# lin2's bias moved from TensorE's accumulation to GpSimd, together with the first norm's shift

### What does this kernel compute?

```python
def _layer_norm(x, g, b):
    mu = jnp.mean(x, axis=-1, keepdims=True)
    var = jnp.var(x, axis=-1, keepdims=True)
    return (x - mu) * jax.lax.rsqrt(var + LN_EPS) * g + b
...
x = _layer_norm(src + attn_out, ln1_g, ln1_b)
ff = jax.nn.gelu(x @ lin1_w.T + lin1_b, approximate=False) @ lin2_w.T + lin2_b
return _layer_norm(x + ff, ln2_g, ln2_b)
```

### What does the change do?

lin2's bias and the first norm's shift no longer come through a matmul. They are added once into a row vector of the constants at the start, and GpSimd adds this vector to y1 behind the gain, 128x512 at a time, twice for each element. The four `bias_row` matmuls at the end of lin2 are gone; those of the expert part stay. The broadcast constants grow from five rows to six, and a broadcast load of lin2's bias takes the place of a load of the shift.

```diff
-            sp.dma_start(rows_raw[0:4, :], rows).then_inc(s_w, 16)
-            sp.dma_start(shift_raw, shift).then_inc(s_w, 16)
+            sp.dma_start(rows_raw[0:2, :], rows).then_inc(s_w, 16)
+            sp.dma_start(lin2_row, lin2_bias.unsqueeze(0).to_broadcast([P, D])).then_inc(s_w, 16)
...
-            sp.dma_start(gains[:], gb.unsqueeze(0).to_broadcast([P, 5, D])).then_inc(s_w, 16)
+            sp.dma_start(gains[:], gb.unsqueeze(0).to_broadcast([P, 6, D])).then_inc(s_w, 16)
...
-            def from_slot(k, pr, w, n_bias, slot):
+            def from_slot(k, pr, w, slot, bias):
...
-                        mm = pe.matmul(dst, slot(k, a)[:, at], w[:, b, k, :],
-                                       start=(k == 0 and c == 0 and (a, b) == HL[0]), stop=False, skip_group_check=True)
-                    if k == FT - 1:
-                        mm = bias_row(dst, n_bias, stop=(c == 1))
+                        last = k == FT - 1 and c == 1 and (a, b) == HL[-1] and not bias
+                        mm = pe.matmul(dst, slot(k, a)[:, at], w[:, b, k, :], start=(k == 0 and c == 0 and (a, b) == HL[0]),
+                                       stop=last, skip_group_check=True)
+                    if k == FT - 1 and bias:
+                        mm = pe.matmul(dst, sel[:], rows_s[:], start=False, stop=(c == 1), skip_group_check=True)
...
-                    mm = from_slot(k, pr, W2, 0, lin2_slot)
+                    mm = from_slot(k, pr, W2, lin2_slot, False)
...
-                    dve.wait_ge(s_yg, 2 * m + pr + 1)
+                    dve.wait_ge(s_yb, 2 * m + pr + 1)
...
             pool.wait_ge(s_rows, 2)
+
+            pool.tensor_tensor(gains[:, 1, :], gains[:, 1, :], lin2_row, ALU.add).then_inc(s_shift, 1)
...
                     pool.tensor_tensor(at, at, gains[:, 0:1, :].to_broadcast([P, 2, D]), ALU.mult).then_inc(s_yg, 1)
+                    pool.wait_ge(s_yg, 2 * m + pr + 1)
+                    pool.tensor_tensor(at, at, gains[:, 1:2, :].to_broadcast([P, 2, D]), ALU.add).then_inc(s_yb, 1)
```

More of the change, by code:

```diff
@@ L22, in reached, with build @@
         eng.wait_ge(sem, count)
-def build(nc, x, wqk, wv, wo, w1, w2, f1, f2, wr, bqk, bl1, bf1, rows, shift, gb, ln1c, ident_in, masks_in, out):
+def build(nc, x, wqk, wv, wo, w1, w2, f1, f2, wr, bqk, bl1, bf1, lin2_bias, rows, gb, ln1c, ident_in, masks_in, out):
     B, S, D = x.shape
@@ L64, in build @@
         rows_s = sb("rows_s", [P, D], F32R)
-        sel = sb("sel", [P, 2, P], F32R)
-        masks = sb("masks", [P, 3])
-        gains = sb("gains", [P, 5, D])
+        sel = sb("sel", [P, P], F32R)
+        masks = sb("masks", [P, 2])
+        gains = sb("gains", [P, 6, D])
         ident = sb("ident", [P, P])
@@ L83, in build @@
         rows_raw = ares[:, 0, :]
-        shift_raw = ares[0:2, 1, :]
+        lin2_row = ares[:, 1, :]
         rows_hi = xT[:, 0, 0, 0:D]
@@ L137, in build @@
         s_rows = sem("bias_rows_split")
+        s_shift = sem("lin2_bias_added_to_shift")
         s_zero = sem("rows_zeroed")
@@ L178, in build @@
         s_yg = sem("y1_gain_applied")
+        s_yb = sem("y1_shift_and_lin2_bias_added")
         s_wg = sem("w1_gain_applied")
@@ L438, in _ @@
             pe.wait_ge(s_kzero, 2)
-            def bias_row(dst, n, stop):
-                return pe.matmul(dst, sel[:, n, :], rows_s[:], start=False, stop=stop, skip_group_check=True)
             def transposes(bank, src):
@@ L635, in ffn2 @@
                             pe.wait_ge(s_o, 4 * o)
-                        mm = from_slot(k, pr, F2, 1, hs2)
+                        mm = from_slot(k, pr, F2, hs2, True)
                     mm.then_inc(s_n2, 1)
@@ L894, in _ @@
             dve.wait_ge(s_w, 16 * N_LOADS)
-            for n in range(2):
-                dve.tensor_scalar(sel[:, n, :], ident[:], 0.0, masks[:, n + 1:n + 2], ALU.mult, ALU.add)
+            dve.tensor_scalar(sel[:], ident[:], 0.0, masks[:, 1:2], ALU.mult, ALU.add)
             q_cols = x1[:].rearrange("p c d -> p (c d)").rearrange("p (k n) -> p k n", k=KT)[:, :, 0:D]
@@ L900, in _ @@
             dve.tensor_scalar(early[2][0], early[2][0], 1.0 / math.sqrt(S), None, ALU.mult).then_inc(s_scaled, 1)
-            dve.tensor_tensor(rows_raw[0:2, :], rows_raw[0:2, :], shift_raw, ALU.add).then_inc(s_scaled, 1)
-            dve.wait_ge(s_scaled, 4)
+            dve.wait_ge(s_scaled, 3)
             dve.tensor_copy(rows_hi, rows_raw).then_inc(s_rows, 1)
@@ L1134, in body @@
                 if prv:
-                    affine(2, m, 0, z, 1, s_ga)
-                    affine(2, m, 1, z, 1, s_ga)
+                    affine(2, m, 0, z, 2, s_ga)
+                    affine(2, m, 1, z, 2, s_ga)
                     scale2(0)
@@ L1302, in shift_x @@
                     at = xr[:, 2 * pr:2 * pr + 2, :]
-                    pool.tensor_tensor(at, at, gains[:, 2:3, :].to_broadcast([P, 2, D]), ALU.add).then_inc(s_xs, 1)
+                    pool.tensor_tensor(at, at, gains[:, 3:4, :].to_broadcast([P, 2, D]), ALU.add).then_inc(s_xs, 1)
                 def shift_v(pr):
@@ L1314, in shift_v @@
                     pool.tensor_tensor(at, raw_v(i, pr).rearrange("p (c d) -> p c d", c=2),
-                                       gains[:, 4:5, :].to_broadcast([P, 2, D]), ALU.add).then_inc(s_v, 1)
+                                       gains[:, 5:6, :].to_broadcast([P, 2, D]), ALU.add).then_inc(s_v, 1)
                 if prv:
@@ L1349, in body @@
                     pool.wait_ge(s_nm[0], 4 * (i + 2))
+                    pool.wait_ge(s_shift, 1)
                     reached(pool, s_y1, 4 * (i + 1))
                     carrier(pool)
-                    pool.tensor_tensor(ares[:], xa[:], gains[:, 3:4, :].to_broadcast([P, CH, D]),
+                    pool.tensor_tensor(ares[:], xa[:], gains[:, 4:5, :].to_broadcast([P, CH, D]),
                                        ALU.add).then_inc(s_acopy, 1)
@@ L1386 @@
     w_in, b_in = arr(L0_attn_in_proj_w), arr(L0_attn_in_proj_b)
-    masks = np.zeros((P, 3), np.float32)
-    masks[1:4:2, 0] = -1.0
+    masks = np.zeros((P, 2), np.float32)
+    masks[1, 0] = -1.0
     masks[0:2, 1] = 1.0
-    masks[2:4, 2] = 1.0
     lin2_b, ffn_b2 = arr(L0_attn_lin2_b), arr(L0_ffn_b2)
@@ L1397 @@
         "bqk": cols(b_in[:2 * d]), "bl1": cols(arr(L0_attn_lin1_b)), "bf1": cols(arr(L0_ffn_b1)),
-        "rows": np.stack([lin2_b, lin2_b, ffn_b2, ffn_b2]),
-        "shift": np.stack([arr(L0_attn_ln1_b), arr(L0_attn_ln1_b)]),
-        "gb": np.stack([arr(L0_attn_ln1_g), arr(L0_attn_ln2_g), arr(L0_attn_ln2_b),
+        "lin2_bias": lin2_b, "rows": np.stack([ffn_b2, ffn_b2]),
+        "gb": np.stack([arr(L0_attn_ln1_g), arr(L0_attn_ln1_b), arr(L0_attn_ln2_g), arr(L0_attn_ln2_b),
                         arr(L0_attn_out_b), b_in[2 * d:]]),
```

### What does the profiler show before the change?

One profiled execution on the slowest core, in us unless ns is written; L12 is line 12 of the kernel. 1 busy time (PEld: TensorE's weight loads), 2 busy tenths in 40 slices (PEclk: granted clock), 3 DMA queues, 4 the chain that ended last, 5 costly groups with the idle time before them and its releaser, 6 DMA issues.

```text
span 3251.9 us, 69824 instructions
## 1 busy us (share of the span) xinstructions
PE 3153.7 (97%) x19616; PEld 2290.7 (70%) x19616; DVE 2420.2 (74%) x4979; ACT 2284.1 (70%) x5442; POOL 2002.9 (62%) x2619
## 2 busy tenths in 40 slices
PE   5889999999999999999999999999999999999998
PEld 3556677776677776677776677776777776777777
DVE  4668777778777778777778777787777787777773
ACT  3667776667776667776678776678776678776773
POOL 4666666656666666666666666666666666666553
PEclk8889999999999999999999999999999999999999
DMA  6333433233422333322333332333332333332210
GB/s 187 76 91 91 105 84 73 80 86 90 103 77 72 80 93 90 103 78 64 84 97 90 95 85 62 86 95 93 91 85 66 83 94 97 88 85 63 75 27 20
DMA packets 171255, 275.20 MB, mean 85 GB/s; under 512 B 13878, under 2 KB 63164, under 8 KB 171196
## 3 DMA queue, kind: packets, MB, share of 16 engines
q1 hardware_dynamic: 171196, 274.48, 32.5%
HBM read 173.76 MB, written 100.66 MB: 84 GB/s over the span
## 4 chain that ended last, share of the span: by engine, by line
PE 87%; issue 2%; DVE 2%; ACT 1%; POOL 0%; DVEq 0%; ACTq 0%; POOLq 0%
PE bl L478 21%; PE score L467 17%; PE score L513 15%; PE pv L529 14%; PE ql L467 8%; PE ql L457 4%; PE pv L467 3%; PE ql L586 2%; PE pv L457 1%; PE ql L449 1%; PE bl L442 1%; DVE negmax L973 1%; PE bl L449 1%; DVE aT L963 1%; ACT aT L756 1%
## 5 line engine op out<-in xcount | busy, mean ns | idle before, releaser
L973 DVE TENSOR_REDUCE negmax<-score 128x1 f32<-128x512 f32 x2048 | 1319.6, 686 | 344.4 <-PE score L513 338.2
L793 ACT ACTIVATE E<-score,negmax 128x512 f32<-128x512 f32 x2048 | 1385.1, 689 | 112.7 <-DVE negmax L973 101.5
L513 PE MATMUL score<-qst,kst 128*128 128x512 f32 x2048 | 781.2, 431 | 19.4 <-ACT E L793 11.1
L1281 POOL TENSOR_TENSOR rZ<-Z,minus_c 128x4 f32<-128x4 f32 x480 | 485.3, 1011 | 502.5 <-ACT E L793 502.3
L513 PEld LDWEIGHTS score<-qst,kst 128*128 128x128 f32 x2048 | 362.7, 189 | 468.4 <-ACT E L793 438.0
L529 PE MATMUL pv<-E,vpad 128*32 128x512 f32 x4096 | 549.7, 609 | 10.8 <-POOL vpad L1288 6.6
L478 PEld LDWEIGHTS bl<-W,hs 128*128 128x128 f32 x3072 | 435.4, 189 | 39.6 <-POOL hs L1262 6.1
L478 PE MATMUL bl<-W,hs 128*128 128x256 f32 x3072 | 450.2, 282 | 5.0 <-POOL hs L1262 5.0
L793 ACT ACTIVATION_READ_ACCUMULATOR E<-score,negmax 128x1 f32 x2048 | 419.1, 205 | 0.0
L467 PE MATMUL score<-xT,F 128*128 128x512 f32 x1536 | 377.1, 401 | 0.0
L467 PEld LDWEIGHTS score<-xT,F 128*128 128x128 f32 x1536 | 285.4, 189 | 115.3 <-issue 50.3
(11 more groups left out here) (140 smaller groups left out, 4518.7 us busy)
## 6 DMA issues: line engine op xcount, KB each, us to landing
qst<-q_scratch SPq DMA_DIRECT2D x256, 256.0 KB, 6.2
kst<-k_scratch SPq DMA_DIRECT2D x256, 256.0 KB, 4.1
k_scratch<-aT SPq DMA_DIRECT2D x192, 256.0 KB
q_scratch<-aT SPq DMA_DIRECT2D x128, 256.0 KB
xin<-in_x SPq DMA_DIRECT2D x32, 512.0 KB, 3.5
xr<-in_x SPq DMA_DIRECT2D x32, 512.0 KB, 3.5
out<-x SPq DMA_DIRECT2D x64, 256.0 KB, 2.2
g<-in_f SPq DMA_DIRECT2D x4, 512.0 KB, 7.0
```

Of the source, the lines that this page charges most:

```text
L513: pe.matmul(SB[j][:], kst[:, par, j, sc * P:(sc + 1) * P], qst[:, 4 * half + j, :], start=True, stop=True).then_inc(s_score, 1)
L793: act.activation(E[:, t % ES, :], SB[t % 4][:], ACT.Exp, bias=negmax[:, t:t + 1], accum_out=Z[:, t // 4, t % 4:t % 4 + 1]).then_inc(s_exp, 1)
L973: dve.tensor_reduce(negmax[:, t:t + 1], SB[t % 4][:], AX.X, ALU.max, negate=True).then_inc(s_max, 1)
L1281: pool.tensor_tensor(rZ[:, gr % 2, :], Z[:, gr, :], minus_c[:], ALU.pow).then_inc(s_rz, 1)
```

### What were the times without the change?

| what | value |
|---|---|
| median of 3 runs | 3255.9 us (3255.81 to 3256.03) |
| the profiled execution's own time | 3253.73 us |
| its span | 3251.9 us |
| TensorE matmul busy | 3153.7 us, 97% of the span |
| VectorE busy | 2420.2 us, 74% |
| ScalarE busy | 2284.1 us, 70% |
| GpSimd busy | 2002.9 us, 62% |
| TensorE's share of the chain that ended last | 87% |

### Did it help?

Change in run time: +0.66%.

The changed kernel is slower: 3276.7 us median (3271.68 to 3281.62, 4 runs) against 3255.9 us, a ratio of 1.0066 with a 95% interval of 1.0048 to 1.0083. In the profiled execution the span grew from 3251.9 to 3273.3 us.

The account below looks back on a forecast made before the run. The prediction took TensorE to set the pace in the middle of the run: 3255.9 - 15.4 (bias matmuls) + 2.6 (adds in the last turn) + 0.5 (loads at the start) = 3243.6 us, with 8 chances in 10 for 3238 to 3251 us.

Parts of the forecast that it names:

- four matmuls per element at 0.12 us on the chain, 15.4 us gained: Middle of the run, TensorE's chain: removing four lin2 bias matmuls from each of 32 elements gains 32 x 4 x 0.12 = 15.4 us.
- let ScalarE follow: Middle of the run: ScalarE, next candidate to set the pace, idled 1.51 us waiting for a maximum, so it can follow TensorE.
- The rival named as the strongest: GpSimd's late vpad writes let 1.3 us reach TensorE every turn: 26 us lost, about 3285 us; slower by over 0.2%: 0.04.
- 1.2 us would be left: GpSimd's first add delays its vpad write to near 1525.7 us; the product reading it starts at 1526.88 us, 1.2 us left.
- let the adds cost nothing in 31 turns: GpSimd's two adds per element, 1.29 us each, fit its idle time and should cost nothing in 31 turns.
- about 2.6 us lost to the adds: Last turn, no attention: TensorE waits for GpSimd's splits of lin2, so both adds lie on the path, about 2.6 us lost.
- 0.5 us for larger loads, a guess: Start of the run: the larger constant loads cost 0.5 us, put down as a guess.

### Why was the prediction wrong?

**The main cause.** A turn is the time from one element's router to the next one's. Without the four bias matmuls, TensorE's clock falls to half for some 3.4 us behind the router's 16 small matmuls in 16 of the 27 turns in the middle of the run, against 2 before, and each fall costs 1.46 us: 14 more of them are 20.4 us. With the two matmuls that stood just ahead of the router put back alone, adding nothing, the kernel took 3248.3 us with 3 falls; with the two behind the router put back instead, it took 3286.3 us with 19. With the six matmuls of lin2 that stand behind the router exchanged with it, it took 3244.0 us with none. The length of the turn alone does not decide it: undisturbed turns (those without a fall) of 97.83 us, before the change, and of 97.87 us, with the two behind put back, go with 2 and 19 falls. The runs show that the place of the matmuls beside the router decides; what in TensorE's work there the clock answers to, they do not show.

**The two levels of the clock.** In half-microsecond slices around a fall the granted clock is 1.00, then 0.50, then 1.00 again. The Trainium skill ("TensorE: Matmul & The Clock Gate", the section "What's actually happening") states that TensorE's clock is gated between 1.2 and 2.4 GHz by how busy the engine has been, and that the measuring runs freely, not in step with the kernel. The trace agrees: the slices show these two levels, and of turns with the same instructions some have a fall and some don't.

**The step that failed: four matmuls per element at 0.12 us on the chain, 15.4 us gained.** The duration was read well, but half of it was not to be had, and a price was missing.
- The two ahead of the router gained nothing: with them alone taken out, the undisturbed turn was 97.87 us, against 97.83 us before. The prediction let ScalarE follow because it sat idle 1.51 us, but that idle time comes later in the turn. Ahead of the router the score tiles waited for the exponentials: three of them took 1.27 us without the two matmuls and 1.03 us with them, so 0.24 us were given back.
- The two behind the router did gain: with all four gone, the undisturbed turn went from 97.83 to 97.64 us, or 5.1 us in the 27 turns. With those two alone taken out it was 97.46 us.
- Against that stand 14 more falls at 1.46 us, 20.4 us. The prediction had no term for the granted clock, though the run before already had two such turns, of 99.3 and 99.4 us.

**The rival named as the strongest was not what made the kernel slower.** It was that GpSimd's adds would make the `vpad` writes late in every turn. In the middle of the run they don't delay TensorE: the prediction said that 1.2 us would be left between the second group's write and the product that reads it, and 1.2 us were left (1329.2 and 1330.42 us). With the adds left out as well, the undisturbed turn was 97.6 to 97.7 us, as with them, and the kernel still took 3267.2 us with 14 falls. But the prediction let the adds cost nothing in 31 turns, and in one of these they did cost something: in the last turn with attention, which has no projections between its score tiles, four products waited 2.5 us in all for `vpad`, against 0.2 us before and 0.2 us with the adds left out, and the turn was 1.7 us longer with no fall of the clock.

**The last turn with lin2: about 2.6 us lost to the adds.** The mechanism was right: TensorE's longest wait for a split there went from 1.50 to 2.85 us, and with the adds left out it was 1.50 us again. The size can't be told apart cleanly, since the clock fell there too: from that turn's router back to the one ahead of it took 64.1 us before, 67.9 us with the adds (mean clock 0.92), and 65.4 us without the adds and the bias matmuls (0.97). With the adds and the two matmuls ahead of the router put back (clock 0.97), all waits for splits there came to 6.5 us against 5.0 us before, which puts the adds at some 1.5 us there, an estimate from the difference of these waits. All that follows the 28th router, the end of the run behind the 27 turns, grew by 9.2 us; its mean clock went from 0.99 to 0.96, and without the adds it still grew by 8.0 us (323.73 against 315.77 us), with the same mean clock of 0.96. How the 9.2 us divide between the clock and the adds was not settled: no run was made for this stretch alone.

**The start: 0.5 us for larger loads, a guess.** The first router, which ends the start of the run, came 2.8 us earlier. From 100 to 197 us the mean clock was 0.91 instead of 0.88. That the larger loads cost 0.5 us is not shown by any run, and why the start was shorter stays open.

**Open.** Why 16, 14 or 19 of 27 turns fall and not all was not settled. Nor was where 0.22 us of idle time of TensorE's weight load ahead of the output projection come from: undisturbed turns have them before the change and with all four matmuls gone, but not with the two ahead of the router put back, and at that place the difference between 97.64 and 97.46 us arises.

### What carries over to other kernels?

Before taking small matmuls out of a chain that TensorE sets, look at what stands next to them: a stretch of short matmuls may keep its clock only because of its neighbours. Here removing 0.5 us of work from a turn cost 1.5 us in 14 more of 27 turns. Cut the trace at one place of the turn and list length and granted clock for each turn. Here that showed two kinds of turn with the same instructions, already before the change, while the mean clock over the span only went from 0.988 to 0.978. Where there are such turns, try the order of the work first: exchanging two pieces turned a loss of 0.66% into a gain of 0.29%, each against the kernel before run beside it. And look at the turns at the end by themselves: adds that cost nothing in the middle made TensorE wait where it had less other work.

### What did the runs show of the hardware that was not expected?

The clock fell without a gap in TensorE's work: in the turn at 1665.86 us the engine was busy for at least 0.48 us in each slice of 0.50 us from 1663.5 us to the fall at 1667.9 us, and yet the clock went to half behind 16 matmuls of 16 columns. The Trainium skill ("TensorE: Matmul & The Clock Gate", the section "HAM oscillation — how this bites in real kernels") ties falls to gaps in which TensorE waits. Here the longest wait found in that stretch was the 0.24 us in front of the router. Page and measurement differ, and the measurement decides: in this kernel the clock fell with no gap to be seen.

The falls come in strings. After the change five turns in a row are long, then three are short, then five are long, three short and six long; with the six matmuls ahead of the router not one is. Within such a string the falls start 98.99 us apart, a little less than the 99.10 us of a turn. So each comes earlier against the router, from 2.2 or 2.3 us behind its start down to 1.7 or 1.8 us, and then the string ends.
